# Second-layer expert biases: one bf16 product of split parts in place of f32 products

**Trace summary.** One profiled execution on the slowest core, in us unless ns is written; L12 is line 12 of the kernel. 1 busy time (PEld: TensorE's weight loads), 2 busy tenths in 40 slices (PEclk: granted clock), 3 DMA queues, 4 the chain that ended last, 5 costly groups with the idle time before them and its releaser, 6 DMA issues.

```text
span 1225.3 us, 21333 instructions
## 1 busy us (share of the span) xinstructions
PE 1074.6 (88%) x4886; PEld 778.4 (64%) x4887; DVE 791.2 (65%) x2156; ACT 503.9 (41%) x1491; POOL 590.1 (48%) x613
## 2 busy tenths in 40 slices
PE   5798999996025998998999899999989999999998
PEld 2355455553013776876778587777858777786887
DVE  7828489996054766667655767676676767656552
ACT  3454422322033244435353534545353454536332
POOL 1113000001677777776775677577667757600000
PEclk9899999999557998999899999999999999999999
DMA  7573777674473333433343334334333433710000
GB/s 238 154 207 142 201 242 249 236 267 169 92 255 102 105 102 88 121 97 101 96 115 85 85 101 116 83 93 118 95 84 100 112 93 92 101 12 19 1 12 12
DMA packets 74326, 146.90 MB, mean 120 GB/s; under 512 B 23257, under 2 KB 47999, under 8 KB 70895
## 3 DMA queue, kind: packets, MB, share of 16 engines
q0 software_dynamic: 25664, 71.30, 22.7%
q1 hardware_dynamic: 34127, 42.60, 11.1%
q10 hardware_dynamic: 14432, 31.95, 7.6%
HBM read 105.77 MB, written 40.05 MB: 119 GB/s over the span
## 4 chain that ended last, share of the span: by engine, by line
PE 56%; issue 5%; POOL 5%; ACT 3%; DVE 2%; ACTq 1%; DMA 0%; DVEq 0%; POOLq 0%
PE ph L1065 19%; PE py L1079 18%; PE psh L1136 14%; POOL G_second L943 3%; ACT G_first L1237 2%; POOL G_third L943 2%; PE psW L1097 1%; PE psW L1113 1%; PE psh L1024 1%; PE psW L1106 1%; PE psS L1045 1%; DVE xo L1387 1%; PE psS L1032 0%; DVE elog L1300 0%; PE psh L1020 0%
## 5 line engine op out<-in xcount | busy, mean ns | idle before, releaser
L1079 PE MATMUL py<-w2s,hT 128*128 128x256 f32 x1024 | 243.0, 380 | 0.0
L1065 PE MATMUL ph<-hacc,w1s 128*128 (+1 forms) x1024 | 242.5, 382 | 0.0
L506 PE MATMUL psf<-wsb,xnT 128*128 128x512 f32 x480 | 234.9, 617 | 0.0
L1387 DVE SCALAR_TENSOR_TENSOR xo<-py,comb,xo 128x256 f32 (+1 forms) x256 | 112.2, 480 | 186.9 <-PE py L1079 185.2
L943 POOL DMA_INDIRECT G_third<-node_rows,ir x168 | 189.3, 1127 | 50.5 <-issue 49.7
L1079 PEld LDWEIGHTS py<-w2s,hT 128*128 128x128 f32 x1024 | 193.4, 190 | 25.7
L1065 PEld LDWEIGHTS ph<-hacc,w1s 128*128 128x128 f32 x1024 | 189.7, 190 | 30.8 <-issue 5.5
L1205 ACT ACTIVATE hT<-ph,b1s 128x256 f32<-128x256 f32 x256 | 106.8, 468 | 239.2 <-PE ph L1065 239.2
L943 POOL DMA_INDIRECT G_second<-node_rows,ir x168 | 173.0, 1030 | 49.5 <-issue 47.9
L943 POOL DMA_INDIRECT G_first<-node_rows,ir x168 | 169.7, 1010 | 49.1 <-issue 46.3
L451 ACT COPY fsb<-psf 128x512 f32<-128x512 f32 x120 | 70.3, 585 | 153.8 <-PE psf L506 147.4
(11 more groups left out here) (255 smaller groups left out, 1280.6 us busy)
## 6 DMA issues: line engine op xcount, KB each, us to landing
node_rows<-fsb ACTq DMA_DIRECT2D x24, 1040.0 KB, 4.8
dlb<-slot_targets SPq DMA_DIRECT2D x33, 512.0 KB, 4.2
node_rows<-fsb ACTq DMA_DIRECT2D x5, 1024.0 KB, 6.6
residual_rows<-xt SPq DMA_DIRECT2D x5, 768.0 KB, 4.6
xin<-residual_rows SPq DMA_DIRECT2D x15, 256.0 KB
out_dram<-xo SPq DMA_DIRECT2D x14, 256.0 KB
xt<-in_x_dram SPq DMA_DIRECT2D x4, 768.0 KB, 5.2
G_first<-node_rows,ir POOLq DMA_INDIRECT x192
```

The source lines that it names most:

```text
L506: mm = eng.matmul(feature_bank(t, c)[:, :], xnT[:, t % TR, k, :], wsb[:, k, 2 * c:2 * c + 2, :].rearrange("p r d -> p (r d)"), start=(k == ...
L1065: mm = eng.matmul(ph[e % 2][:, hh * J * P:(hh + 1) * J * P] .rearrange("p (j n) -> p j n", j=J), w1s[:, k, e, hh * P:(hh + 1) * P], hacc[: ...
L1079: mm = eng.matmul(py[e % 2][:, j * D:(j + 1) * D], hT[:, e % 2, hh, j, :], w2s[:, hh, e, :], start=(hh == 0), stop=(hh == KD - 1))
L1387: eng.scalar_tensor_tensor(acc, py[e % 2][:, j * D:(j + 1) * D], comb[:, bass.ds(r * J + j, 1), e], acc, ALU.mult, ALU.add).then_inc(s_ya, 1)
```

**Timings so far.**

| | before |
|---|---|
| time, median of 3 (lowest to highest) | 1222.19 us (1220.27 to 1226.03) |
| the profiled execution's own time | 1227.13 us |
| its span | 1225.3 us |
| TensorE products busy | 1074.6 us (88%) |
| VectorE busy | 791.2 us (65%) |
| ScalarE busy | 503.9 us (41%) |
| GpSimd busy | 590.1 us (48%) |
| chain that ended last: TensorE, issue, GpSimd, ScalarE, VectorE | 56%, 5%, 5%, 3%, 2% |
| up products (L1065) on the chain | 19% |
| down products (L1079) on the chain | 18% |
| slot sums (L1136) on the chain | 14% |
| bias product (L1097) on the chain | 1% |

**Computes.**

```python
rw, re = jax.lax.top_k(probs, TOP_K)
rw = rw / jnp.maximum(rw.sum(-1, keepdims=True), 1e-12)
combine = jnp.zeros((N, E), tokens.dtype).at[jnp.arange(N)[:, None], re].set(rw)
out = tokens
for e in range(E):
    h = jax.nn.gelu(tokens @ w1[e] + b1[e], approximate=False)
    y = h @ w2[e] + b2[e]
    out = out + combine[:, e:e + 1] * y
```

**Patch.** Shares and biases are each split into three bf16 parts (the rounded value, the rounded rest, and the rest of that). The three share parts and the three bias parts are laid out on 96 rows so that one bf16 product sums all nine pairs. The biases are loaded nine times at the start of the stage and split there by VectorE; the shares are split by VectorE at the end of each window. The turn of the shares becomes a bf16 product with a bf16 identity. The copy into comb moves ahead of the splitting, and the signal that the shares are ready moves behind it.

```diff
--- before.py
+++ after.py
@@ -806,7 +806,8 @@
         w1s = sb("w1s", [P, KD, X, D], F32)
         w2s = sb("w2s", [P, KD, X, D], F32)
         b1s = sb("b1s", [P, X, KD], F32)
-        b2s = sb("b2s", [X, D], F32)
+        b2f = sb("b2f", [3 * 32, D], F32)
+        b2p = sb("b2p", [3 * 32, D], BF16)
         rws = sb("rws", [P, KD, X], F32)
         with ExitStack() as c4:
             G = [G_first, sb("G_second", [P, C, ROW], F32, c4), sb("G_third", [P, C, ROW], F32, c4)]
@@ -847,7 +848,9 @@
             mk = sb("mk", [P, J, 2, X], F32, c4)
             combs = sb("combs", [P, J, X], F32, c4)
             warm = sb("warm", [1, 1], F32, c4)
-            cT = sb("cT", [X, J, P], F32, c4)
+            cparts = sb("cparts", [P, J, 3, 32], BF16, c4)
+            cT = sb("cT", [3 * 32, J, P], BF16, c4)
+            ident16 = sb("ident16", [P, P], BF16, c4)
             hT = sb("hT", [P, 2, KD, J, P], F32, c4)
             psh = pb("psh", c4, (P, 1024))
 
@@ -857,7 +860,7 @@
             psW = pb("psW", c4)
             psT = psW[:, :].rearrange("p (k j n) -> p k j n", k=KD, j=J)
             psL = psW[:, 0:J * X].rearrange("p (j e) -> p j e", j=J)
-            psC = psW[0:X, 0:J * P].rearrange("p (j n) -> p j n", j=J)
+            psC = psW[0:3 * 32, 0:J * P].rearrange("p (j n) -> p j n", j=J)
             psB = psW[:, :].rearrange("p (j d) -> p j d", j=J)
             ph = [pb(f"ph{e}", c4) for e in range(2)]
             py = [pb(f"py{e}", c4) for e in range(2)]
@@ -895,14 +898,16 @@
             s_ct = sem("combine_turned")
             s_cc = sem("combine_copied")
             s_b2 = sem("bias_rows_done")
+            s_bl = sem("biases_loaded")
+            s_bp = sem("bias_parts_ready")
             s_h = sem("hidden_done")
             s_ge = sem("hidden_activated")
             s_y = sem("expert_rows_done")
             s_ya = sem("expert_rows_added")
             s_fw = sem("expert_weights_loaded")
             s_out = sem("output_stored")
-            FW = 16 * (2 + 3 * KD)
-            KW = 35
+            FW = 16 * (1 + 3 * KD)
+            KW = 40
             YA = J * X + 1
             TURNS = NC // DEPTH
             s_xl = sem("residual_loaded")
@@ -957,12 +962,15 @@
 
                 @block.sync
                 def _(eng):
+                    eng.wait_ge(s_bp, 1)
+                    for m in range(3):
+                        for n in range(3):
+                            eng.dma_start(b2f[m * 32 + n * X:m * 32 + (n + 1) * X, :], b2).then_inc(s_bl, 16)
                     with nc.allow_non_contiguous_dma(reason="small transposed loads"):
                         eng.dma_start(b1s[:, :, :], b1.rearrange("e (k p) -> p e k", p=P)).then_inc(s_fw, 16)
                         for k in range(KD):
                             eng.dma_start(rws[:, k, :], router_w[:, k * P:(k + 1) * P].rearrange("e p -> p e"))\
                                .then_inc(s_fw, 16)
-                    eng.dma_start(b2s[:, :], b2).then_inc(s_fw, 16)
                     for k in range(KD):
                         eng.dma_start(w1s[:, k, :, :], w1[:, k * P:(k + 1) * P, :].rearrange("e p d -> p e d"))\
                            .then_inc(s_fw, 16)
@@ -999,7 +1007,7 @@
 
                 @block.tensor
                 def _(eng):
-                    eng.wait_ge(s_z, 5)
+                    eng.wait_ge(s_z, 8)
                     cell = eng.alloc_register("open_cell")
                     done = eng.alloc_register("windows_done")
                     packed = eng.alloc_register("chunk_cells")
@@ -1089,12 +1097,13 @@
                             if e == 0:
                                 eng.wait_ge(s_cm, r + 1)
                                 for j in range(J):
-                                    tr = eng.transpose(psC[:, j, :], combs[:, j, :], ident[:, :])
+                                    tr = eng.matmul(psC[:, j, :], cparts[:, j, :, :].rearrange("p a x -> p (a x)"),
+                                                    ident16[:, :], start=True, stop=True)
                                 tr.then_inc(s_ct, 1)
                             if e == 1:
                                 eng.wait_ge(s_cc, r + 1)
                                 for j in range(J):
-                                    mm = eng.matmul(psB[:, j, :], cT[:, j, :], b2s[:, :], start=True, stop=True)
+                                    mm = eng.matmul(psB[:, j, :], cT[:, j, :], b2p[:, :], start=True, stop=True)
                                 mm.then_inc(s_b2, 1)
                             if v is None:
                                 continue
@@ -1276,13 +1285,26 @@
                     eng.engine_nop().then_inc(s_ge, 4)
                     eng.engine_nop().then_inc(s_y, 2)
                     eng.engine_nop().then_inc(s_ya, 4)
+                    eng.memset(b2f[:, :], 0.0).then_inc(s_bp, 1)
                     eng.memset(hacc[:, :, :], 0.0).then_inc(s_z, 1)
+                    eng.memset(cparts[:, :, :, :], 0.0).then_inc(s_z, 1)
+                    eng.tensor_copy(ident16[:, :], ident[:, :]).then_inc(s_z, 1)
+                    eng.wait_ge(s_bl, 16 * 9)
+                    eng.tensor_copy(b2p[:, :], b2f[:, :]).then_inc(s_bp, 1)
+                    eng.wait_ge(s_bp, 2)
+                    eng.tensor_tensor(b2f[:, :], b2f[:, :], b2p[:, :], ALU.subtract).then_inc(s_bp, 1)
+                    eng.wait_ge(s_bp, 3)
+                    eng.tensor_copy(b2p[0:64, :], b2f[0:64, :]).then_inc(s_bp, 1)
+                    eng.wait_ge(s_bp, 4)
+                    eng.tensor_tensor(b2f[0:32, :], b2f[0:32, :], b2p[0:32, :], ALU.subtract).then_inc(s_bp, 1)
+                    eng.wait_ge(s_bp, 5)
+                    eng.tensor_copy(b2p[0:32, :], b2f[0:32, :]).then_inc(s_z, 1)
                     done = eng.alloc_register("windows_done")
                     eng.reg_mov(done, 0)
                     K = 15
                     eng.memset(ends[:, :, 0:1], -BIG).then_inc(s_st3, 1)
                     eng.memset(begs[:, :, C:C + 1], -BIG).then_inc(s_st3, 1)
-                    eng.wait_ge(s_z, 5)
+                    eng.wait_ge(s_z, 8)
 
                     n = [0]
 
@@ -1466,9 +1488,18 @@
                         do(eng.tensor_tensor(share[:, :, 1:2], share[:, :, 0:1], second[:, :, :], ALU.mult))
                         do(eng.tensor_tensor(mk[:, :, :, :], mk[:, :, :, :],
                                              share[:, :, :].unsqueeze(3).to_broadcast([P, J, 2, X]), ALU.mult))
-                        eng.tensor_tensor(combs[:, :, :], mk[:, :, 0, :], mk[:, :, 1, :], ALU.add).then_inc(s_cm, 1)
+                        do(eng.tensor_tensor(combs[:, :, :], mk[:, :, 0, :], mk[:, :, 1, :], ALU.add))
+                        do(eng.tensor_copy(comb[:, bass.ds(v * J + J, J), :], combs[:, :, :]))
+
+                        for n in range(3):
+                            part = cparts[:, :, :, n * X:(n + 1) * X]
+                            ins = eng.tensor_copy(part, combs[:, :, :].unsqueeze(2).to_broadcast([P, J, 3, X]))
+                            if n == 2:
+                                ins.then_inc(s_cm, 1)
+                            else:
+                                do(ins)
+                                do(eng.tensor_tensor(combs[:, :, :], combs[:, :, :], part[:, :, 0, :], ALU.subtract))
                         eng.wait_ge(s_cm, v + 2)
-                        do(eng.tensor_copy(comb[:, bass.ds(v * J + J, J), :], combs[:, :, :]))
                         assert m[0] == KW, m
 
                     def chunk(c, b, i, last=False):
```

**Effect.** Change in run time: +0.83%.

The changed kernel takes 1233.37 us, median of 4 runs (1230.60 to 1236.57), against 1222.79 us for the kernel before on the same chip (4 runs). The ratio is 1.0083, 95% interval 1.0060 to 1.0107: 10.6 us slower. The forecast was 1222 us, range 1213 to 1231.

What follows compares the result with a forecast made beforehand. The prediction took TensorE to set the pace of a window; about 15 us off its products against about 14 us of added VectorE steps, with the start hidden, gave no change: 1222 us, range 1213 to 1231 us.

Steps and rivals of the forecast that it cites:

- The products give about 0.9 us a window: TensorE, each window: cheaper bf16 bias products save 0.84 us and turns 0.10 us; about 15 us over 16 windows.
- The five steps go one to one into the wait: VectorE, between shares and next chunk's logits: five steps of about 0.21 us lengthen TensorE's wait, 13 to 15 us in all.
- The last three windows: No chunk follows; two up products and a down product come before the shares are needed and hide the added steps.
- The start costs nothing: Stage start: eight more VectorE operations and nine small loads, 3 to 5 us, hidden as the chain runs over the gathers.
- The sum is -15 + 14, no change: Whole kernel: product savings against added VectorE steps, indistinguishable from no change; chance of staying within 0.5% 0.58.
- The strongest way to a slower end: Rounding copies take 0.32 us a step, start loads not hidden: about 6 us more, 1229 us; slower by over 0.5%: 0.22.
- rival: Slower end, 1229 us, or faster end, 1215 us (VectorE delay hidden in half the chunks); over 0.5% slower 0.22, faster 0.2.

Runs made afterwards that it cites:

- the three variants that also have its start: Changed kernel with five filler products in the wait (1232.89 us), with four of the five added steps out (1210.11 us), with one filler product (1221.01 us).

**Why the prediction was wrong.**

The forecast was no change, 1222 us; measured were 1233.4 us, 10.6 us slower.

**The main cause is TensorE's clock.** The five added steps on VectorE lengthen TensorE's wait for the next chunk's logits behind a window to 0.65 to 1.93 us, where it was at most 0.5 us. The waits for these logits are 17.4 us in all, against 2.3 us before and one wait of 3.2 us for a late gather. The granted clock falls from 1.00 to 0.5, for 3 to 7 us each time: ten times in the second stage of the profiled execution against four, 40.9 us against 20.4 us. Four of the ten come right behind the lengthened wait, where the kernel before has none. All four timed runs of the changed kernel had a mean clock of 0.939 to 0.945; none of 33 runs of the kernel before taken with the experiments was under 0.948. With one idle product, whose result nobody reads, put into that wait and nothing else changed, the kernel had 20.4 us at half clock, as the kernel before, and took 1221.0 us, 12 us less and level with before. The same kind of filler in the kernel before, where the wait is short, made no difference (1222.9 us).

Point by point:

- *The products give about 0.9 us a window.* Right, a little low: 1.08 us. The product (1.06 to 0.22 us) and the turn (0.22 to 0.11 us) are as forecast; the rest is the up product behind them (1.92 to 1.73 us). Over 16 windows 17 us.
- *The five steps go one to one into the wait, 1.0 to 1.2 us for each of 13 windows.* Right in mechanism and nearly in size: 1.34 us in the window measured. With four of the five steps taken out, stretches at full clock got 1.0 us shorter. In stretches with one window and one chunk that keep the full clock, after is 0.0 to 0.5 us longer than before, so these two terms do cancel there. The last three windows, with no chunk behind them, are 1.1 us shorter each, so the steps are hidden there, as forecast.
- *The start costs nothing.* Right as far as one profiled execution of each kernel can tell. The first window began at 413.2 us in the changed kernel, and in the three variants that also have its start at 409.9, 411.5 and 411.6 us. Without that start it was 411.7 us in the kernel before, 413.3 us with the five steps added to it and 411.7 us with one idle product added. So nothing ties the 1.5 us between before and after to the new start.
- *The sum is -15 + 14, no change.* This is the step that failed. It priced the longer wait by its length alone, at the speed TensorE had before, and so put the time at half clock behind it at nothing without a reason. It was 20.5 us more of half clock, which can cost up to 10 us (an estimate: half of it). With the five steps alone on the kernel before, 17 us of steps cost 22.7 us (1245.3 us; interval of the cost 16 to 28); with four of them taken out of the changed kernel, 11 to 13 us of steps gave back 23 us (1210.1 us).
- *The strongest way to a slower end: slow copies and a start that is not hidden, 1229 us.* Its terms add up to 6 us and so to 1228 us. Neither happened (a copy's median is 0.19 us). The range failed with it, since no rival let the clock change.

The trace of before held the hint: its four half-clock stretches, one of them from 587 us on, just behind a wait of 1.34 us. What decides whether a given wait is followed by a fall stays open. In the changed kernel ten of the waits behind windows were 1.16 us or longer, and six of these were followed by no fall (one of 1.61 us among them). Six of its ten falls come elsewhere, behind waits for other work, most of them as long as before (1.53 us in both at one place, 1.75 against 1.34 us at another), against four before. One execution each does not tell whether those two more are chance. "TensorE: Matmul & The Clock Gate" of the Trainium skill, Part 1, says that the monitor runs free and does not start anew with the kernel, and gives this as the reason why the rise of the clock comes at another point from run to run. The spread of one and the same kernel (the ten runs with one filler: clock 0.944 to 0.956, 1218 to 1230 us) would fit the same for its falls and does not prove it.

**What to carry to other kernels.**

A wait of the engine that sets the pace has two prices: its length, and on TensorE the half-clock stretch that may follow it. When a change makes TensorE's work shorter and its waits longer by the same amount, the sum need not be zero; compare the granted clock by stretch (windows view) before adding up terms. Look first for a way to move the small vector steps off the wait; a single idle product in the wait is a cheap test of whether the clock is at fault. Keep it to one: with five, instructions were loaded again in every turn of TensorE's loop, and 1233 us stayed 1233 us.

**What the runs showed of the hardware.**

- The clock fell to 0.5 after waits of no more than 1.4 to 1.9 us, though not after each of them, between stretches in which TensorE was busy all but throughout. Each fall lasted some 3.5 us, or about twice that, and slowed slot products from 2.90 to 4.40 us for twelve.
- Ten more product records in TensorE's loop (five f32 products, two passes each) at each of two places turned a wait of 1.6 us at the loop's boundary into one of 4.12 us, with no engine in the profile that releases it, and the transfers of instructions rose from 24 to 78 packets, 0.39 to 1.28 MB. One product did neither.
- The same small copy on VectorE (128 by 48, f32 to bf16) takes 0.19 us in the median and 0.41 us at times.
